# Partial sums of the output projection inside the last attention group, with its weights loaded a group earlier

## The diff under test

The raw weights of the first half are loaded, and split by GpSimd, in the group before the last, over tensors that are dead by then. The adapter's softmax goes by two steps a tile, and its values run in steps 25 to 39 through one pair of banks. From step 35 on TensorE does seven eighths of the products of four output tiles within the last group (84 matmuls), and those of the other four tiles directly behind it. The raw weights of the second half land at steps 41 to 44, over the adapter's tensors, and are split by ScalarE and GpSimd. The last group's own rows are added and split by halves.

```diff
-        adp = Region(keep.at - CC * T * 4 - CC // 2 * T * 4)
+        adp = Region(keep.at - 2 * CC * T * 4)
         asc = adp("asc", [P, AH, T], F32)
         a_e = adp("a_e", [P, 2, NH, AK], F32)
         a_s = adp("a_s", [P, 2, 3, NH], F32)
-        assert adp.at <= keep.at - CC * T * 4
+        assert adp.at <= keep.at - 2 * CC * T * 4 + 4 * T * 4
         y_sum = Region(keep.at - CC * T * 4)("y_sum", [P, G, T], F32)
-        pa_lo = Region(over_w + CC * HALF * 4)("pa_lo", [P, AH, T], F32R)
+        e_place = ((2, 3), (4, 5), (0, 1), (6, 7))
+        w_early = [tuple(Region(over_w + i * CC * P * 4)(f"w_early{q}_{i}", [P, 2, HALF], F32R) for i in places)
+                   for q, places in enumerate(e_place)]
+        w_early_raw = [Region(over_w + places[1] * CC * P * 4)(f"w_early_raw{q}", [P, 2, HALF], F32)
+                       for q, places in enumerate(e_place)]
...
-        pa = adp("pa_hi", [P, AH, T], F32R), pa_lo
+        w_second_raw = Region(adp.at)("w_second_raw", [P, CC, HALF], F32)
+        pa_hi = adp("pa_hi", [P, AH, T], F32R)
+        pa_lo_at = (4, 6, 7)
...
+                    else:
+                        if k in EARLY_HI_AT:
+                            pool_early_weights_hi(pool, EARLY_HI_AT.index(k))
+                        for q, at_steps in enumerate(EARLY_LO_AT):
+                            if k in at_steps:
+                                pool_early_weights_lo(pool, q, at_steps.index(k))
...
+                if k in PROJ_WEIGHTS_AT and more == 1:
+                    sp_early_weights(sp, PROJ_WEIGHTS_AT.index(k))
...
+            dense_weights_lo(pool, Dense("proj"), 1)
...
+            act_y(act, G - 1, 3, 0)
             act.wait_ge(SA.st_ready, HA.slots * G)
-            act_dense_weights(act, Dense("proj"), 0, (0, 1))
-            act_y(act, G - 1, 3, 0)
-            act_dense_weights(act, Dense("proj"), 0, (2, 3))
-            act_adapter_hi(act, G - 1)
+            act_dense_weights(act, Dense("proj"), 1, (0, 1))
+            for half in range(2):
+                act_adapter_last(act, half)
+            act_dense_weights(act, Dense("proj"), 1, (2, 3))
...
-            dense_weights_lo(dve, Dense("proj"), 0, (0, 1))
             dve_a_result_reciprocals(dve, G - 1)
             for half in range(2):
                 a_result_add(dve, G - 1, half)
-            dense_weights_lo(dve, Dense("proj"), 0, (2, 3))
-
             for half in range(2):
                 a_result(dve, G - 1, half)
-            dve.wait_ge(y_mul, 2 * G)
-            dve_adapter_y(dve, G - 1, rden[:])
-            dve.wait_ge(ad_hi, G)
-            dve.tensor_tensor(xt[1][:, G - 1, :], y_sum[:, G - 1, :], raw(xt[0][:, G - 1, :]),
-                              ALU.subtract).then_inc(ad_lo_last, 1)
+                dve_adapter_last(dve, half)
+            for half in range(2):
+                dve_adapter_last_lo(dve, half)
...
-        AD_FIRST, AD_STEP = 3, 3
-        AD_MAX, AD_EXP, AD_SUM, AD_TURN, AD_HI, AD_LO = 1, 2, 3, 6, 6, 7
-        AV_FIRST, AV_STEP = AD_FIRST + AD_STEP * (TT - 1) + AD_LO + 1, 2
+        AD_FIRST, AD_STEP = 3, 2
+        AD_MAX, AD_EXP, AD_SUM, AD_TURN, AD_HI, AD_LO = 0, 1, 2, 5, 5, 5
+        AV_FIRST, AV_STEP = AD_FIRST + AD_STEP * (TT - 1) + AD_LO + 3, 2
+
+
+
+        PAIRS = ((0, 1), (2, 3))
+        PARTIAL_AT = {35: ((0, 0), (0, 1)), 36: ((0, 2),), 37: ((0, 3),), 38: ((0, 4),), 40: ((0, 5),), 42: ((1, 0), (1, 1)),
+                      43: ((0, 6),), 44: ((1, 2), (1, 3)), 45: ((1, 4),), 46: ((1, 5),), 47: ((1, 6),)}
...
+        def proj_tile_bank(t):
+
+            return banks[:, (2, 3, 0, 1, 4, 5, 6, 7)[t], :]
+
+        def pe_partial(pe, tiles, c):
+
+            if c == 0:
+                for q in range(4):
+                    pe.wait_ge(SD.w_lo, q + 1)
+                if tiles == PAIRS[0]:
+                    pe.wait_ge(SA.max_used, HA.items * 4 * G)
+                if tiles == PAIRS[1]:
+                    pe.wait_ge(ad_y, G)
+            if tiles == PAIRS[0]:
+                pe.wait_ge(ad_lo, c + 1)
+            for t in tiles:
+                for m, (x, a) in enumerate(PRODUCTS):
+                    pe.matmul(proj_tile_bank(t), xt[x][:, c, t * P:(t + 1) * P], w_early[c // 2][a][:, c % 2, :],
+                              start=c == 0 and m == 0, stop=False)
...
-        ATTENDED_AT = (1, 9, 11, 13, 21, 23, 25)
-        PROJ_WEIGHTS_AT = (33, 34, 37, 38)
+        ATTENDED_AT = (1, 5, 9, 11, 13, 15, 18)
+        PROJ_WEIGHTS_AT, SECOND_WEIGHTS_AT = (12, 25, 30, 43), (41, 42, 43, 44)
+        EARLY_HI_AT, EARLY_LO_AT = (27, 31, 36, 45), ((28, 30), (33, 35), (38, 40), (46, 47))
+
+        def sp_early_weights(sp, q):
+
+            if q == 0:
+                sp.wait_ge(SA.proj_done, proj_count(G - 1, Q1))
+            elif q == 1:
+                sp.wait_ge(SA.proj_done, proj_count(G - 1, K1))
+                sp.wait_ge(akv_mm, G)
+            elif q == 2:
+                sp.wait_ge(rope_done, rope_count(G - 1, 3))
+            else:
+                sp.wait_ge(SA.proj_done, proj_count(G - 1, V1))
+            sp.dma_start(w_early_raw[q][:], w_proj[0, :, 2 * q:2 * q + 2, :]).then_inc(SD.w_in[q], 16)
+
+        def pool_early_weights_hi(pool, q):
+
+            pool.wait_ge(SD.w_in[q], 16)
+            pool.tensor_copy(w_early[q][0][:], w_early_raw[q][:]).then_inc(SD.w_hi, 1)
+
+        def pool_early_weights_lo(pool, q, part):
+
+            pool.wait_ge(SD.w_hi, q + 1)
+            lo = pool.tensor_tensor(w_early[q][1][:, part, :], w_early_raw[q][:, part, :], raw(w_early[q][0][:, part, :]),
+                                    ALU.subtract)
+            if part == 1:
+                lo.then_inc(SD.w_lo, 1)
...
+            if k in SECOND_WEIGHTS_AT:
+                q = SECOND_WEIGHTS_AT.index(k)
+                sp.wait_ge(ad_mm, G)
+                sp.dma_start(w_second_raw[:, 2 * q:2 * q + 2, :], w_proj[1, :, 2 * q:2 * q + 2, :]).then_inc(SD.w_in[q], 16)
...
-                elif g == 1:
-                    pe.wait_ge(SA.max_used, HA.items * 4 * G)
                 else:
-                    pe.wait_ge(ad_y, g - 1)
+                    pe.wait_ge(ad_y, g)
                 for h in range(2):
                     for n, (a, x) in enumerate(PRODUCTS):
                         mm = pe.matmul(av_banks(g)[:, h * HALF:(h + 1) * HALF], av[0:used, a, g, :],
-                                       pa[x][0:used, c, h * HALF:(h + 1) * HALF], start=n == 0, stop=n == 2)
+                                       adapter_part(x, c, slice(0, used), slice(h * HALF, (h + 1) * HALF)),
+                                       start=n == 0, stop=n == 2)
                 mm.then_inc(ad_mm, 1)
+            for pair, c in PARTIAL_AT.get(k, ()):
+                pe_partial(pe, PAIRS[pair], c)
...
-            g = av_group(k, 2)
+            g = av_group(k)
+            if g == G - 1:
+                act.wait_ge(ad_mm, G)
+                act.copy(y_sum[:, G - 1, :], av_banks(g)).then_inc(ad_y, 1)
...
+        def act_adapter_last(act, half):
+
+            cols = slice(half * HALF, (half + 1) * HALF)
+            act.wait_ge(ad_y, G + half + 1)
+            act.copy(xt[0][:, G - 1, cols], y_sum[:, G - 1, cols]).then_inc(ad_hi, 1)
+
+        def dve_adapter_last(dve, half):
+
+            cols = slice(half * HALF, (half + 1) * HALF)
+            dve.wait_ge(y_mul, 2 * (G - 1) + half + 1)
+            dve.wait_ge(ad_y, G + half)
+            dve.tensor_tensor(y_sum[:, G - 1, cols], y_sum[:, G - 1, cols], rden[:, cols], ALU.add).then_inc(ad_y, 1)
+
+        def dve_adapter_last_lo(dve, half):
+
+            cols = slice(half * HALF, (half + 1) * HALF)
+            dve.wait_ge(ad_hi, G + half)
+            dve.tensor_tensor(xt[1][:, G - 1, cols], y_sum[:, G - 1, cols], raw(xt[0][:, G - 1, cols]),
+                              ALU.subtract).then_inc(ad_lo_last, 1)
...
-            pe.wait_ge(ad_lo, G - 1)
-            pe_dense(pe, PROJ)
+            pe.wait_ge(SA.lo_done, HA.slots * G)
+            for t in range(4, TT):
+                if t == 7:
+                    pe.wait_ge(SA.y_in, 8 * G)
+                for c in range(CC - 1):
+                    pe_partial(pe, (t,), c)
+            for t in range(TT):
+                if t % 4 == 0:
+                    pe.wait_ge(ad_lo_last, t // 4 + 1)
+                for m, (x, a) in enumerate(PRODUCTS):
+                    mm = pe.matmul(proj_tile_bank(t), xt[x][:, CC - 1, t * P:(t + 1) * P], w_early[3][a][:, 1, :],
+                                   start=False, stop=m == 2)
+                mm.then_inc(SD.tile, 1)
+            pe_dense(pe, PROJ, TT)
...
-                if not d.ffn and i == 0:
-
-                    pe.wait_ge(SA.lo_done, HA.slots * G)
-                    for early in range(RING):
-                        if early == 3:
-                            pe.wait_ge(SA.y_in, 8 * G)
-                        for c in range(CC - 1):
-                            if early == 0 and c % 2 == 0:
```

(70 more changed lines are left out.)

## The computation

```python
x = x + attn_a(layernorm(x))     # T = C = 1024, 32 heads of 32, causal, plus an adapter of 10 tokens
x = x + ffn(layernorm(x))        # base product + 8 LoRA experts weighted by sparsemax of a router
x = x + attn_b(layernorm(x))
x = x + ffn(layernorm(x))
...
# attn_a
y = softmax(causal(q @ k.T / sqrt(32))) @ v
y = y + gating * softmax(q @ adapter_k.T / sqrt(1024)) @ adapter_v
return y @ w_proj.T
```

## The kernel as it stood

| | |
|---|---|
| median of three runs | 1072.77 us (1071.3 to 1073.0) |
| profiled execution | 1073.91 us, span of the slowest core 1071.8 us |
| TensorE matmul busy | 988.8 us, 92% of the span |
| VectorE busy | 750.0 us, 70% |
| ScalarE busy | 570.1 us, 53% |
| GpSimd busy | 431.1 us, 40% |
| TensorE's share of the chain that ended last | 73%, VectorE's 12% |

### One profiled run, no edit

How to read it: one execution, slowest core, us unless ns; L and a number is a source line. 1 busy time by engine, 2 the same in 40 slices (tenths; PEclk the granted TensorE clock), 3 DMA queues, 4 the chain that set the end, 5 groups by cost and what they waited for, 6 DMA issues and landing times.

```text
span 1071.8 us, 15040 instructions; the slowest of 8 cores (1066.5 to 1071.8 us)
## 1 busy us (share of the span) xinstructions
PE 988.8 (92%) x4792; PEld 768.4 (72%) x4792; DVE 750.0 (70%) x1796; ACT 570.1 (53%) x1175; POOL 431.1 (40%) x516
## 2 busy tenths in 40 slices
PE   2998999999999999999999877899999999999868
PEld 1776777777777777777777655578876888876647
DVE  7757878878878878878778879744683247718752
ACT  4515776777777777777767757812022011217610
POOL 3114646746647647548466248700240000014310
PEclk9999999999999999999999978989999999997969
DMA  8051143333343432442432454264102021125001
GB/s 257 1 133 52 41 109 97 102 83 82 110 101 85 114 96 76 97 99 79 111 97 57 110 149 122 92 212 153 38 1 79 1 86 73 58 67 159 6 1 39
DMA packets 39356, 94.43 MB, mean 88 GB/s; under 512 B 13390, under 2 KB 14446, under 8 KB 39278
## 3 DMA queue, kind: packets, MB, share of 16 engines
q1 hardware_dynamic: 38222, 92.35, 31.1%
q0 software_dynamic: 1056, 1.13, 0.4%
HBM read 47.09 MB, written 10.44 MB: 54 GB/s over the span
## 4 chain that ended last, share of the span: by engine, by line
PE 73%; DVE 12%; SPq 4%; DMA 3%; issue 3%; ACT 3%; ACTq 0%; DVEq 0%
PE banks L847 18%; PE banks L1919 15%; PE banks L728 9%; PE banks L592 5%; PE banks L676 5%; PE banks L459 2%; SPq L644 2%; PE banks L2161 2%; PE banks L1909 2%; PE banks L2267 2%; DMA d_col<-y_out 2%; DVE prob L704 2%; PE banks L874 1%; PE banks L2235 1%; PE banks L1858 1%
## 5 line engine op out<-in xcount | busy, mean ns | idle before, releaser
L688 ACT ACTIVATE banks<-banks 128x512 f32<-128x512 f32 (+3 forms) x384 | 184.3, 480 | 108.4 <-PE banks L676 106.7
L704 DVE TENSOR_TENSOR prob<-banks,prob 128x512 fp32r<-128x512 f32 (+3 forms) x384 | 210.5, 549 | 6.9 <-ACT prob L697 6.2
L728 PE MATMUL banks<-prob,vst 128*66 128x512 f32 (+3 forms) x768 | 204.0, 348 | 10.2 <-ACT y_out L743 10.2
L662 POOL TENSOR_SCALAR_AFFINE_SELECT prob<-prob 128x256 fp32r<-128x256 f32 x256 | 112.6, 442 | 224.7 <-DVE prob L704 223.3
L697 ACT CAST prob<-banks 128x512 fp32r<-128x512 f32 (+3 forms) x384 | 184.8, 481 | 8.5
L847 PE MATMUL banks<-xt_hi,w_keys_values 128*128 128x512 f32 x448 | 156.9, 398 | 0.0
L592 PE MATMUL banks<-kst,qst 96*128 96x512 f32 (+3 forms) x384 | 138.1, 361 | 9.0 <-DVE m_row_lo L609 5.0
L728 PEld LDWEIGHTS banks<-prob,vst 128*66 128x66 f32 x768 | 100.8, 140 | 63.0 <-issue 23.2
L676 PE MATMUL banks<-qst,kst 98*128 98x512 f32 (+3 forms) x384 | 138.7, 361 | 7.2 <-DVE prob L704 3.5
L627 DVE TENSOR_REDUCE m_part<-banks 128x1 f32<-128x512 f32 x128 | 87.7, 685 | 42.8 <-PE banks L592 42.2
L676 PEld LDWEIGHTS banks<-qst,kst 98*128 98x128 f32 x384 | 73.8, 192 | 38.0 <-DVE prob L704 13.7
(11 more groups left out here) (284 smaller groups left out, 1925.0 us busy)
## 6 DMA issues: line engine op xcount, KB each, us to landing
wq_raw<-w_qkv_dram SPq DMA_DIRECT2D x24, 512.0 KB, 3.8
X<-x_in_dram SPq DMA_DIRECT2D x8, 1024.0 KB, 10.6
qst<-srcq_hi SPq DMA_DIRECT2D x64, 128.0 KB, 2.3
kst<-srck_hi SPq DMA_DIRECT2D x64, 128.0 KB, 2.4
w_raw<-w_base_dram SPq DMA_DIRECT2D x12, 512.0 KB, 5.5
qst<-srcq_lo SPq DMA_DIRECT2D x32, 128.0 KB, 2.4
kst<-srck_lo SPq DMA_DIRECT2D x32, 128.0 KB, 2.4
y<-y_out SPq DMA_DIRECT2D x64, 64.0 KB, 2.0
```

The costliest lines, as they stand in the source:

```text
L662: pool.affine_select(out=corner, in_=corner, compare_op=ALU.is_ge, fill=0.0, base=0, pattern=[[0, 2], [1, P]], channel_multiplier=-1).then ...
L688: act.activation(scores, scores, ACT.Exp, scale=SCALE_A).then_inc(SA.exp_done, 1)
L704: dve.tensor_tensor(prob[:, 1, u % HA.ring, 0:q1 - q0], main_bank(u)[:, 0:q1 - q0], raw(prob[:, 0, u % HA.ring, 0:q1 - q0]), ALU.subtract) ...
L728: mm = pe.matmul(y_bank_a[:, q0 - half * HALF:q1 - half * HALF], vst[:, kt, value_slot(g, j), :], prob[:, s, u % HA.ring, 0:q1 - q0], star ...
```

## Measured

Run time stayed within half a per cent, down by 0.45%.

The changed kernel takes 1067.79 us (median), the kernel before 1072.77 us beside it: ratio 0.9955, interval 0.9939 to 0.9971, 5.0 us faster. Some runs fell in a slower state of the chip (here one, of 1155.5 us) and count in the medians, but not in the ratios, so differences between runs go by the ratios where it matters. The profiled execution took 1069.8 us.

What follows compares the result with a forecast made beforehand. The projection was taken as bound by TensorE, its start set by the last group's end. The sum 1072.8 - 26.6 + 19.1 - 4 + 5.5 gave 1066.8 us, between 1060 and 1073.

Steps and rivals of the forecast that it cites:

- 26.6 us leave from behind the group, so 7.5 us are gained even if no matmul finds TensorE idle: Behind the last group: 0.96 + 3.38 + 22.21 us go; 84 matmuls cost 19.1 us inside it at full clock.
- The split of the weights: Behind the last group, splitting the first weights takes 0.96 us on ScalarE and 3.38 on VectorE, which leave the chain.
- 4 us of the 84 matmuls fill idle time: Inside the last group TensorE idles 3.2 of 20 us before its last steps, clock 0.91; 4 us counted as filled.
- 5.5 us for VectorE, by the additions that now come before step 36, and for stalls: Last group: charge for additions moved where VectorE sets the pace, partly falling out of later steps, and for stalls.
- five additions, 6 us: Last group: five of seven additions of 1.22 us now come before step 36, 6 us more than there was.
- The last rows' chain and the second half's weights cost nothing: Behind the last group: reciprocals, transfers and halves hide behind the other four tiles' 84 matmuls; second weights add nothing.
- The rival of the forecast: Last group: partial products block TensorE's queue, the group grows 31 us against 26.6 leaving, 1077 us; chance of slower 0.12.

## Looking back

### Why the prediction was right, with terms off in size or in cause

The forecast was 1066.8 us, 6.0 us faster, between 1060 and 1073; measured 1067.79 us, 5.0 us faster (ratio 0.9955, interval 0.9939 to 0.9971).

**The main cause.** The kernel is faster because 84 matmuls of the projection run inside the last attention group, in time that TensorE would partly have idled. With these matmuls put back directly behind the group, and all else as changed, the kernel took 1075.67 us, slower than before (ratio 1.0020, interval 1.0006 to 1.0035): their place is worth 0.65%, 7 us. In the traces, on the mean of the eight cores, the last twelve of the group's 48 steps take 14.9 us without them and 26.6 us with them, and the last six of them take 1.4 us more between the last step and the rest of the projection. So the 84 matmuls cost 13.1 us there and 19.1 us behind.

**What was given back.** What the change does beside this is worth something by itself: with the matmuls behind the group, the adapter's softmax and values in their old steps, two pairs of banks and the old distances between engines, the kernel took 1070.60 us, 2.4 us less than before (ratio 0.9978, interval 0.9967 to 0.9990). Left of the change in that kernel are the weights loaded and split a group early, the second half's weights and the last rows by halves. But in the full change VectorE adds the adapter's values in the very step in which TensorE makes them, and ScalarE and GpSimd follow one step sooner too. With that alone put back in (the other undone parts staying undone) the kernel took 1076.18 us (ratio 1.0029, interval 1.0017 to 1.0041), 5.5 us more. One pair of banks instead of two added nothing that can be measured (1076.55 us, ratio 1.0033), nor did the packing of the softmax by itself (1075.67 us, ratio 1.0020). So the sum goes, by the ratios and against the kernel before: -2.4 (early weights and what is left with them) + 5.5 (lost step of slack) + 0.4 - 1.4 (one pair, packing; both within the intervals) - 7.0 (84 matmuls in the group) = about -5. These runs undo one part after the other, so the sum must come out; in another order the parts might be priced otherwise. The matmuls in the group, together with the packing, the one pair and the short distances that came with them, bring 2.5 us net (ratio 0.9978 to 0.9955, with intervals that just overlap). In the profiled executions they bring next to nothing: the first 168 matmuls of the projection are done at 733.9 us without all of this and at 733.6 us with it, on the mean of the cores.

**The terms of the forecast, on the mean of the eight cores.**

- *26.6 us leave from behind the group, so 7.5 us are gained even if no matmul finds TensorE idle.* Mis-sized: 5.1 us. The split of the weights, 4.3 us in the forecast, gives 2.9: between the end of the group's last step (its split into a high and a low part) and the block of the projection's matmuls behind the group 4.6 us passed before and 1.7 us in the changed kernel with the 84 matmuls put back behind, since the last values of the attention still stand there; the split had run partly beside them. The other 2.2 us are the 84 matmuls behind the group. Before they took 21.3 us; on the slowest core the granted clock was 0.71 over 700 to 710 us, between its two levels, after TensorE had been busy for only 5.71 of the 10 us from 690 us on. After they take 19.06 us, at 1.00, the higher level (2.4 GHz).
- *4 us of the 84 matmuls fill idle time.* Mis-sized the other way: 19.1 - 13.1 = 6.0 us.
- *5.5 us for VectorE, by the additions that now come before step 36, and for stalls.* The size came out, the cause did not. Step 35 ended 8.9 us later, and the twelve steps behind it, without the 84 matmuls, take 3.5 us less than before (14.9 against 18.4): 5.4 us together. The forecast counted five additions, 6 us, as new before step 36; by the traces one had ended by the end of step 35 before (core 5) and five in the change (core 3), so four are new, 4.9 us. And where they lie, from step 20 to step 35, the kernel before needs 22.3 us and the change with a single load issued later (see the end of this point) 22.6 us. The delay arises elsewhere. By step 20 the change is 6.0 us late: there the packed softmax, with the loads that move with it, puts 4.5 us (658.8 against 654.3 us with and without it, the matmuls behind in both). The other 2.9 us come up to step 35 (25.2 us against 22.3), in a queue that the forecast did not look at. There the load of the seventh group's attended rows waited 4.2 to 6.2 us for a store, and the running maximum's rows, which the next scores need, stood behind it. With the load issued three steps later the kernel took 1064.95 us, 2.8 us less than the change.
- *The last rows' chain and the second half's weights cost nothing.* Right: the last eighths follow the 84 matmuls at once (717.93 + 19.06 = 736.99 us), and the second half follows those.

The terms add up as measured: -2.9 - 2.2 - 19.1 + 13.1 + 8.9 - 3.5 = -5.7 us, which is what the projection is ahead (733.6 against 739.3 us). That the total came so close is in part luck: one gain was put 2.4 us too high, the other 2.0 us too low, and the price in the middle has the right size for another cause. The rival of the forecast, products that block TensorE's queue until the group is 31 us longer, did not come: the group ended 17.1 us later (711.4 against 694.3 us).

**What stays open.** The lost step of slack was priced with the adapter's old steps and with no matmuls in the group; what it costs in the full change was not tried. The extra steps' length was found by undoing the distances of three engines together, so which of them counts most is not known. Nor was it tried which of the early weights, the second half's weights and the last rows by halves gives the 2.4 us, or how much of the 4.5 us by step 20 is the softmax and how much the loads.

### What to carry to other kernels

When independent matmuls are moved into a stage that another engine paces, price them by that stage's own steps: here 13.1 us for 19.1 us of work. Where a stage is shortened so that producer and consumer share a step, look for what that costs before more work is added: here 5.5 us, over twice what the early weights and the parts left with them had given. And read the issuing queue of the DMAs like any engine: a load that has to wait belongs behind those that need not.

### What the runs showed that I had not expected

- One waiting load in SyncE's queue held TensorE up for 3.3 us on core 3 and 3.6 us on core 1, where the store ahead of it kept the queue for about 6 us against 4.2 to 5.2 us on the others. These two were the slowest cores of that execution (the 84 matmuls behind the group start at 717.8 and 717.9 us, the others at 712.4 to 714.8). With that load issued three steps later the eight start between 707.4 and 711.9 us. The Trainium skill, "DMA: Bandwidth & Descriptors", section "Anatomy of one DMA — SWDGE (gpsimd) path", says that a semaphore wait of a DMA is done by the issuing sequencer ahead of dispatch. The trace agrees: no issue between 656.44 and 662.37 us.
- The maximum's rows, one partition wide, landed 6.0 us after issue (611.77 us, core 3) while loads of the adapter's scores and of 512 KB of weights were under way. With these weights loaded four steps later, behind the rows, the group's first step ended 3.3 us earlier, and nothing of it was left at the end (1070.02 against 1067.79 us).
- Two pairs of banks against one made no difference (1076.18 and 1076.55 us), in the kernel with the adapter's old steps and the 84 matmuls behind the group, though TensorE's waits for the additions read 3.0 us there with one pair: they did not set the time.
